# Signals once per four columns, pieces, one-hots and visits in a sorted graph convolution

**Profiler page.** The page is one execution under the profiler, slowest core; times in us unless marked ns, Lnnn a source line. Parts: engine busy times, 40 slices in busy tenths (PEclk is TensorE's granted clock), DMA queues, the critical chain, the costliest instruction groups (busy, mean ns, idle before and its releaser), DMA issues.

```text
span 6743.3 us, 144311 instructions
## 1 busy us (share of the span) xinstructions
PE 5228.4 (78%) x29086; PEld 4665.5 (69%) x29087; DVE 4220.4 (63%) x14836; ACT 2320.5 (34%) x6689; POOL 4507.2 (67%) x4730
## 2 busy tenths in 40 slices
PE   7978898999999999989899999988888888000000
PEld 7736676776767877988899999988888888000000
DVE  9988989899799798765676666555555555000000
ACT  8977878888688696011000000000000011000000
POOL 0026655675767777777677777777777776777777
PEclk9988989999899798555555555555555555555555
DMA  1011110111111111122111111111111121111111
GB/s 38 16 53 22 22 20 18 23 26 18 26 23 25 26 25 26 29 42 42 29 26 26 26 26 26 26 26 26 26 26 26 33 42 37 50 54 50 54 54 52
DMA packets 204396, 212.05 MB, mean 31 GB/s; under 512 B 82306, under 2 KB 120080, under 8 KB 204138
## 3 DMA queue, kind: packets, MB, share of 16 engines
q0 software_dynamic: 150720, 154.64, 12.4%
q1 hardware_dynamic: 24994, 43.16, 1.9%
q10 hardware_dynamic: 28552, 12.93, 0.7%
HBM read 164.86 MB, written 45.55 MB: 31 GB/s over the span
## 4 chain that ended last, share of the span: by engine, by line
PE 58%; POOL 18%; issue 10%; DVE 4%; DMA 3%; DVEq 1%; ACT 0%; ACTq 0%; POOLq 0%; SPq 0%
PE ps L758 44%; PE ps L648 14%; POOL acc L473 11%; POOL scratch L440 7%; DMA scratch<-table,source 3%; DVE late L1094 1%; DVE acc L1115 1%; DVE place_i L1068 0%; PE ps L783 0%; DVE prt_onehot L901 0%; DVE late L1105 0%; DVEq L1113 0%; PE ps L775 0%; ACT late L543 0%; DVE acc L1032 0%
## 5 line engine op out<-in xcount | busy, mean ns | idle before, releaser
L440 POOL DMA_INDIRECT scratch<-table,source x3910 | 3748.7, 959 | 1954.6 <-issue 1082.2
L758 PEld LDWEIGHTS ps<-scratch,late 128*128 128x128 f32 x21248 | 4072.2, 285 | 506.7 <-issue 337.0
L758 PE MATMUL ps<-scratch,late 128*128 x21248 | 4044.3, 368 | 261.9 <-SPq L397 135.3
L1115 DVE TENSOR_TENSOR acc<-acc,ps 128x128 f32 x5312 | 1474.5, 278 | 1157.1 <-PE ps L758 1132.7
L1105 DVE TENSOR_SCALAR late<-order,target 128x256 f32<-128x256 f16 x4550 | 1722.1, 379 | 176.4 <-issue 115.4
L543 ACT ACTIVATE late<-prt_onehot,scratch 125x128 f16<-125x128 f16 x4000 | 1237.2, 387 | 200.3 <-DVE prt_onehot L901 140.8
L648 PE MATMUL ps<-late 125*128 125x472 f16 x4000 | 1124.1, 367 | 10.2 <-DVE late L1094 6.4
L473 POOL DMA_INDIRECT acc<-lookup,scratch x800 | 754.8, 943 | 272.1 <-issue 243.5
L619 ACT ACTIVATE acc<-acc,dinv (+1 forms) x196 | 57.5, 340 | 2434.2 <-DVE acc L1115 2434.2
L1094 DVE TENSOR_SCALAR late<-ramp,tcol 125x472 f16<-125x472 f16 x2000 | 686.2, 346 | 0.2 <-PE ps L648 0.2
L554 ACT ACTIVATE late<-distance,one_col 128x256 f32<-128x256 f16 x762 | 387.1, 508 | 200.9 <-PE ps L758 122.6
(11 more groups left out here) (136 smaller groups left out, 1178.8 us busy)
## 6 DMA issues: line engine op xcount, KB each, us to landing
scratch<-table,source POOLq DMA_INDIRECT x3910, 2.4
out<-acc SPq DMA_DIRECT2D x40, 640.0 KB, 3.0
acc<-lookup,scratch POOLq DMA_INDIRECT x800, 2.4
late<-embT SPq DMA_DIRECT2D x50, 128.0 KB, 2.7
table<-acc SPq DMA_DIRECT2D x14, 448.0 KB, 3.0
table<-acc ACTq DMA_DIRECT2D x49, 128.0 KB
lookup<-acc ACTq DMA_DIRECT2D x49, 128.0 KB
acc<-edge_index SPq DMA_DIRECT2D x2, 875.0 KB
```

What stands on the lines that cost most here:

```text
L440: pool.indirect_dma_start(out=place, out_offset=None, in_=table[r], in_offset=bass.IndirectOffsetOnAxis(ap=source[:, t:t + 1], axis=0)).th ...
L758: last = pe.matmul(visit_ps[odd * W8 + k][:, n * FEAT:(n + 1) * FEAT], target_onehot[:, odd * W8 + k, n * P:(n + 1) * P], row, start=True, ...
L1115: dve.tensor_tensor(dst, dst, visit_ps[odd * W8 + k].rearrange("p (n f) -> p n f", f=FEAT), ALU.add).then_inc(visits_added, 1)
```

**Timings so far.**

| what | value |
|---|---|
| median of three executions | 6739.5 us (6732.22 to 6740.27) |
| the profiled execution's own time | 6744.99 us |
| its span in the profile | 6743.3 us, 144311 instructions |
| busy, share of the span | PE 78%, PEld 69%, DVE 63%, ACT 34%, POOL 67% |
| chain of waits that ended last | PE 58%, POOL 18%, issue 10%, DVE 4%, DMA 3% |
| sort alone and sort with visits | least-rank reductions from 341.2 to 2620.6 us |
| PE busy, matmul records, clock in 1100 to 1200 us | 86.78 us, 598, 0.95 |
| PE busy, matmul records, clock in 3900 to 4000 us | 100.00 us, 471, 0.50 |

**Task.**

```python
def gcn_conv(x, W, b, row, col, num_nodes):
    h = x @ W
    loop = jnp.arange(num_nodes, dtype=row.dtype)
    row_sl = jnp.concatenate([row, loop])
    col_sl = jnp.concatenate([col, loop])
    deg = segment_sum(ones_like(col_sl), col_sl)
    dinv = jax.lax.rsqrt(jnp.maximum(deg, 1.0))
    msg = h[row_sl] * (dinv[row_sl] * dinv[col_sl])[:, None]
    return segment_sum(msg, col_sl) + b
h1 = gcn_conv(emb, W1, b1, row, col, NTOKEN)      # 64 -> 128
lookup = gcn_conv(h1, W2, b2, row, col, NTOKEN)   # 128 -> 64
return lookup[input]                              # input: 512 x 200
```

**Patch.** Four signals are sent once per four instead of once per one: columns placed (TensorE), pieces made (ScalarE), column one-hots and target one-hots (VectorE), and visits multiplied (TensorE). Whoever waits for them waits at the first of each four. The signal of ScalarE's target one-hots stays one by one, and so does that of the adds. All counts and credits are scaled to match.

```diff
-CREDIT = 8
-VISIT_CREDIT = 2 * W8
+HALF8 = W8 // 2
+CREDIT = 2
+VISIT_CREDIT = 2 * W8 // 4
...
             def scale_column(s, j, b):
-                act.wait_ge(columns_placed, s * W8 + (j + 1))
+                if j % HALF8 == 0:
+                    act.wait_ge(columns_placed, s * 2 + (j // HALF8 + 1))
                 for k in range(2):
-                    act.activation(piece[0:EP, k, j, :], prt_onehot[0:EP, b, j, :], ACT.Copy,
-                                   scale=digit[k][0:EP, bass.ds(s * W8 + j, 1)]).then_inc(pieces_ready, 1)
+                    made = act.activation(piece[0:EP, k, j, :], prt_onehot[0:EP, b, j, :], ACT.Copy,
+                                          scale=digit[k][0:EP, bass.ds(s * W8 + j, 1)])
+                if j % HALF8 == HALF8 - 1:
+                    made.then_inc(pieces_ready, 1)
...
             def place_column(s, j):
-                pe.wait_ge(pieces_ready, s * (2 * W8) + (2 * j + 2 + PIECE_CREDIT))
-                pe.wait_ge(tcol_onehots, s * W8 + (j + 1))
+                if j % HALF8 == 0:
+                    pe.wait_ge(pieces_ready, s * 2 + (j // HALF8 + 1 + PIECE_CREDIT))
+                    pe.wait_ge(tcol_onehots, s * 2 + (j // HALF8 + 1))
                 for k in range(2):
                     last = add(place_ps[k], piece[0:EP, k, j, :], tcol_onehot[0:EP, j % TRING, :])
-                last.then_inc(columns_placed, 1)
+                if j % HALF8 == HALF8 - 1:
+                    last.then_inc(columns_placed, 1)
...
             def multiply_visit(r, g, k, odd, alone=False):
-                if alone:
-                    pe.wait_ge(target_onehots, g * W8 + (k + 2 - ALONE * len(ON_ACT)))
-                elif k in ON_ACT:
+                if k % SHARE == 0:
+                    pe.wait_ge(target_onehots, g * 2 + (k // SHARE + 2))
+                if not alone and k in ON_ACT:
                     pe.wait_ge(act_onehots, g * len(ON_ACT) + (ON_ACT.index(k) + 2))
-                else:
-                    pe.wait_ge(target_onehots, g * ON_DVE + (dve_rank(k) + 2))
...
-                last.then_inc(visits_multiplied, 1)
+                if k % SHARE == SHARE - 1:
+                    last.then_inc(visits_multiplied, 1)
...
             def column_onehot(s, j, b):
-                dve.wait_ge(columns_placed, s * W8 + (j + 1 + CREDIT - TRING))
-                dve.tensor_scalar(tcol_onehot[E, j % TRING, :], ramp[E, 0:CV], tcol[E, b, j:j + 1], None,
-                                  ALU.is_equal).then_inc(tcol_onehots, 1)
+                if j % HALF8 == 0:
+                    dve.wait_ge(columns_placed, s * 2 + (j // HALF8 + 1))
+                made = dve.tensor_scalar(tcol_onehot[E, j % TRING, :], ramp[E, 0:CV], tcol[E, b, j:j + 1], None, ALU.is_equal)
+                if j % HALF8 == HALF8 - 1:
+                    made.then_inc(tcol_onehots, 1)
...
-                dve.wait_ge(visits_multiplied, g * W8 + (k + 1 + VISIT_CREDIT - RING))
-                dve.tensor_scalar(target_onehot[:, odd * W8 + k, :], order[:, :], target[:, bass.ds((g - r * BATCHES) * W8 + k, 1)], None,
-                                  ALU.is_equal).then_inc(target_onehots, 1)
+                dve.wait_ge(visits_multiplied, g * 2 + (k // SHARE + 1 + VISIT_CREDIT - RING // SHARE))
+                made = dve.tensor_scalar(target_onehot[:, odd * W8 + k, :], order[:, :], target[:, bass.ds((g - r * BATCHES) * W8 + k, 1)], None,
+                                         ALU.is_equal)
+                if k in (SHARE - 1, W8 - 1 if alone else max(m for m in range(W8) if m not in ON_ACT)):
+                    made.then_inc(target_onehots, 1)
```

More of the change, by code:

```diff
@@ L78 @@
 ON_ACT = (2, 5, 7)
-ON_DVE = W8 - len(ON_ACT)
 LOW = 2 * P
@@ L94 @@
 MARK = 1 << 16
-assert NT % ET == 0 and CV <= RW and BATCHED * W8 == EC and GROUPS % 2 and NB == HIGH and BN == LOW and NT % SCALED == 0
+assert SHARE - 1 not in ON_ACT and NT % ET == 0 and CV <= RW and BATCHED * W8 == EC and GROUPS % 2 and NB == HIGH and BN == LOW and NT % SCALED == 0
 assert all(n % SPAN == 0 for n in SORTED[:-1]) and all(n % 2 == 0 for n in SORTED + VISITS_AFTER) and FIRST_ALONE % 2 == 0
 assert ALONE <= VB0[CHUNKS - 1] and ALONE + GROUPS <= BATCHES and NB // 2 % 2 and UNITS * SPAN <= SORT0[CHUNKS - 1]
-assert OUT_GROUPS * OUT_GROUP == OUT_TILES and OUT_SLOTS * OUT_GROUP <= NT and TRING <= CREDIT
+assert OUT_GROUPS * OUT_GROUP == OUT_TILES and OUT_SLOTS * OUT_GROUP <= NT and TRING == W8 and SHARE == HALF8
 assert P * NT // NIBBLE + 1 <= HALF and NIBBLE * LOW == CODE and RANKS <= 512 and W8 % SHARE == 0 and HBUF * HIGH <= 2 * NT
@@ L103 @@
 assert CV * P < MARK and MARK // P % RW == 0 and CV <= P * VP and SLOTS + (VP + 4) * NB <= 4 * CV
-def dve_rank(k):
-    return k - sum(m < k for m in ON_ACT)
 def chunk_of(n):
@@ L399, in _ @@
             count_landings(0)
-            sp.wait_ge(pieces_ready, PIECE_CREDIT + BATCHED * 2 * W8)
+            sp.wait_ge(pieces_ready, PIECE_CREDIT + BATCHED * 2)
             sp.dma_start(ask_i, r_input.rearrange("(p t) -> p t", p=P)).then_inc(ask_loaded, 16)
@@ L457, in _ @@
                         done = r * BATCHES + VB0[c0] + min(n - RINGB - GB0[c0] + LAG, VBS[c0] - 1) + 1
-                        pool.wait_ge(visits_multiplied, done * W8 + VISIT_CREDIT)
+                        pool.wait_ge(visits_multiplied, done * 2 + VISIT_CREDIT)
                         pool.sem_inc(waits_passed, 1)
@@ L551, in act_onehot @@
                 act.wait_ge(distances, n + 1)
-                act.wait_ge(visits_multiplied, g * W8 + (k + 1 + VISIT_CREDIT - RING))
+                act.wait_ge(visits_multiplied, g * 2 + (k // SHARE + 1 + VISIT_CREDIT - RING // SHARE))
                 act.activation(target_onehot[:, odd * W8 + k, :], distance[:, 0:BN], ACT.Relu, bias=one_col[:, 0:1],
@@ L1087, in partition_onehots @@
                     dve.wait_ge(rank_step, s * RANK + 4)
-                    dve.wait_ge(pieces_ready, s * (2 * W8) + (PIECE_CREDIT - 2 * W8))
+                    dve.wait_ge(pieces_ready, s * 2 + (PIECE_CREDIT - 2))
                 rows_equal(prt_onehot[E, b, half, :], P, ramp[E, 0:P], prt16[E, half, :]).then_inc(rank_step, 1)
             def column_onehot(s, j, b):
-                dve.wait_ge(columns_placed, s * W8 + (j + 1 + CREDIT - TRING))
-                dve.tensor_scalar(tcol_onehot[E, j % TRING, :], ramp[E, 0:CV], tcol[E, b, j:j + 1], None,
-                                  ALU.is_equal).then_inc(tcol_onehots, 1)
+                if j % HALF8 == 0:
[3 more added lines that the diff above has]
+                    made.then_inc(tcol_onehots, 1)
             def load_blocks(r, g):
@@ L1102, in target_onehot_of @@
                     return
-                dve.wait_ge(visits_multiplied, g * W8 + (k + 1 + VISIT_CREDIT - RING))
-                dve.tensor_scalar(target_onehot[:, odd * W8 + k, :], order[:, :], target[:, bass.ds((g - r * BATCHES) * W8 + k, 1)], None,
-                                  ALU.is_equal).then_inc(target_onehots, 1)
+                dve.wait_ge(visits_multiplied, g * 2 + (k // SHARE + 1 + VISIT_CREDIT - RING // SHARE))
[3 more added lines that the diff above has]
+                    made.then_inc(target_onehots, 1)
             def add_visit(g, k, odd):
                 if k % SHARE == 0:
-                    dve.wait_ge(visits_multiplied, g * W8 + (k + SHARE + VISIT_CREDIT))
+                    dve.wait_ge(visits_multiplied, g * 2 + (k // SHARE + 1 + VISIT_CREDIT))
                 dve.wait_ge(visits_added, g * W8 + (k + ADD_CREDIT))
@@ L1138, in decode @@
             def decode(c):
-                dve.wait_ge(columns_placed, (SORT0[c] + SORTED[c]) * W8 + CREDIT)
+                dve.wait_ge(columns_placed, (SORT0[c] + SORTED[c]) * 2 + CREDIT)
                 n = [0]
@@ L1331, in _ @@
             dve.wait_ge(visits_added, 2 * BATCHES * W8 + ADD_CREDIT)
-PIECE_CREDIT = 2 * 2 * W8
+PIECE_CREDIT = 2 * 2
 BASE_STEPS = 25
```

**Outcome.** Change in run time: +7.5%.

The changed kernel takes 7239.7 us (median of 8, 7231.42 to 7268.64) against 6738.9 us (8 runs, 6725.64 to 6743.04) for the kernel before: ratio 1.0749, interval 1.0734 to 1.0763, that is 501 us slower. The profiled spans are 7254.3 and 6743.3 us, 511 us apart.

A forecast was written before the change was run, and what follows sets the result against it. The prediction took nearly full engines (TensorE 96, VectorE 94, ScalarE 93 of 100 us) and a new VectorE-TensorE loop as the bound. Loop costs of 270 and about 20 us, less 70 back, gave +220: 6960 us, range 6790 to 7150.

The forecast's parts named there:

- Fewer signals gain nothing where the engines are packed: Batches that sort and add visits together: dropping three of four waits and signals counted as zero gain on nearly full engines.
- A loop arises: Between VectorE and TensorE in each sorting batch: 9.2 us round against 7.9 to 8.0, so 1.2 us more per batch.
- Inside the loop the way goes over VectorE: Loop's middle: 3.7 us from one-hot 3 to the end of one-hot 7, then about 2.7 us for columns 4 to 7.
- 1.2 us for 224 batches are 270 us, and 20 us for 26 batches that only sort: Sort stage: the loop adds 270 us in batches that also add visits, about 20 us in those that only sort.
- The whole loop priced at full clock, a lower clock only named as what would take the time above the range: TensorE during the sort: a thinner stream might lower its clock, putting the time above the range; no size given.
- 70 us come back after the sort: After the sort: a longer sort lets GpSimd's gathers run up to a ring ahead, returning 70 us.
- The second pass doesn't change: Second pass: ample one-hots in its two-batch ring, so no change in time.

**Why the prediction had the direction and the loop right and the size wrong.**

The main cause of the 501 us: the column one-hots are now signalled once per four, and that closes a loop between VectorE and TensorE in every sorting batch. The first column waits for the fourth one-hot, which VectorE makes behind the least ranks of the next batch (the reduction), which wait for matmuls that TensorE issues behind the last column of the batch before. At full clock the loop makes a batch 9.24 us instead of 8.07, and the wait that it leaves on TensorE brings the granted clock down to 1.2 GHz for 3.4 us in more than half of the batches. With this one signal put back to one by one the kernel took 6764.1 us against 6734.1; with this one signal alone made coarse in the kernel before it took 7210.5 us.

The prediction was 6960 us, with a range of 6790 to 7150; it came to 7239.7 us. Point by point:

- *Fewer signals gain nothing where the engines are packed.* Nearly so. With only the four other signals coarse (columns placed, pieces, VectorE's target one-hots, visits multiplied), the batches that sort and add visits together went from 8.03 to 7.96 us, but the whole kernel was 30 us slower. The median column one-hot took 333 ns before and 335 ns after, with its signal and with one in four. The Trainium skill, "VectorE: DVE Perf Modes", section "The DRAIN you can't avoid", reports eight copies that took 13.88 us with a semaphore after each and 13.88 us with one after the last. By that rule, the trace agrees.
- *A loop arises: column 0 of eight waits for column one-hot 3, that one for the reduction, that one for rank_before (the matmuls that the reduction reads) behind column 7; it is 9.2 us long, so a batch costs 1.2 us more.* Right in kind and in length. One batch of the trace goes round in 9.23 us, and the mean of the batches at full clock is 9.24.
- *Inside the loop the way goes over VectorE: 3.7 us from one-hot 3 to one-hot 7, for which column 4 waits, then 2.7 us for columns 4 to 7.* Not so in the trace. TensorE's own work from column 0 to column 4 took 3.84 us and ended last; one-hot 7 was ready 0.12 us before column 4 in a batch at full clock. Columns 4 to 7 took 2.94 us (3.01 in the trace before), and two of the hand-overs 0.06 and 0.04 us instead of 0.1. That the sum came out is in part luck, as the two ways were nearly equal, and the difference matters below: what slows TensorE between columns 0 and 4 lengthens the batch in full.
- *1.2 us for 224 batches are 270 us, and 20 us for 26 batches that only sort.* Nearly right for the loop alone. In the changed kernel with useless matmuls put into TensorE's wait the clock stays up, and 217 intervals from batch to batch are 284 us longer than before; 29 us of these lie in the five intervals at the ends of chunks, and the rest is 1.2 us for each of the others. Sorting alone costs 30 us in the changed kernel, not 20.
- *The whole loop priced at full clock, a lower clock only named as what would take the time above the range.* This is the step that failed: the term was left at zero and measured 218 us. TensorE's busy time in a window of this stage falls from 96.45 to 82.62 us in 100, with a wait of 1.7 to 1.9 us in each batch, and the half-clock stretches in the sort rise from 18 to 148. In such a batch TensorE takes 5.50 us from column 0 to column 4 instead of 3.84, all on the way that ends last, so the batch takes 10.89 us instead of 9.23. Seven useless matmuls put in the wait took the stretches back to 18 and 204 us off the kernel. The trace before gave no case of this kind to read a price from: its clock of 0.95 in 1100 to 1200 us is one stretch of 10.2 us at half clock around a single wait of 9.80 us. The Trainium skill, "TensorE: Matmul & The Clock Gate", section "A second HAM failure mode: psum-queue depth-cycling", tells of a kernel in which short, frequent idles between groups of matmuls made the clock swing between its two levels, and of throughput lost to it. By that rule, the trace agrees.
- *70 us come back after the sort, because gathers run ahead.* Half of it: from the last reduction to the last add of the first pass it is 618.5 us before and 585.4 after, 33 us.
- *The second pass doesn't change.* Right: 2491.7 against 2493.1 us.

With 284, 218 and 30 us, some 10 us in the seven intervals counted in neither group, and 33 us back, the two spans' 511 us are told.

After the result a further idea fell in part: that the place of one-hot 3 in VectorE's order was all. With one-hots 2 and 3 made ahead of the reduction and all signals still coarse, the kernel took 6906.2 us, not about 6740, since one-hot 7 stayed behind the reduction and the loop only shrank to 8.65 us. No order that opens the loop with coarse signals was tried.

**What to carry to other kernels.**

Before making a signal coarser, write down the order of both engines and look at what stands in the producer's program ahead of the last item of a group: if that waits for something behind the consumer's use of the same kind of group, the coarse signal makes a loop, and its length is a sum of rows. Where two engines work side by side between two points of the loop, add up both ways and take the longer. Then ask how long TensorE will now idle in each round, and price TensorE's part of the loop at the lower clock as well. A signal saved on an engine that has its next instruction ready gave next to nothing here.

**What was unexpected of the hardware.**

In the changed kernel TensorE waited 1.7 to 1.9 us once in each batch, and behind such a wait the granted clock fell to 1.2 GHz for 3.4 us again and again: in 2500 to 2600 us TensorE was busy 82.62 us and the mean clock was 0.91. With column one-hots 2 and 3 made ahead of the reduction, and all signals coarse, TensorE waited 1.14 us in a batch, it was busy 86.52 us in the same window, and the clock was 1.00. Matmuls with zero weights held it up as well: with 1.56 us of them in the wait it was 1.00 in 1100 to 1200 us, and the kernel with more work was the faster one, 7035.5 against 7239.7 us.
